# Output experts of a mixture block: another split between ScalarE and VectorE, and a later closing sum

**Profiler page.** The page is one execution under the profiler, slowest core; times in us unless marked ns, Lnnn a source line. Parts: engine busy times, 40 slices in busy tenths (PEclk is TensorE's granted clock), DMA queues, the critical chain, the costliest instruction groups (busy, mean ns, idle before and its releaser), DMA issues.

```text
span 305.8 us, 4134 instructions
## 1 busy us (share of the span) xinstructions
PE 251.3 (82%) x1250; PEld 176.4 (58%) x1250; DVE 224.6 (73%) x593; ACT 153.8 (50%) x390; POOL 162.6 (53%) x205
## 2 busy tenths in 40 slices
PE   1649799989869758779887997699999999979981
PEld 0526565555434527566445775486787868757750
DVE  7595677798536799684569878558667776878796
ACT  4125576556653323851528215265656565665761
POOL 5561078744674241493303454676667666663773
PEclk9995699999998999999999979899999999997997
DMA  6599100000000000000000000000000000000000
GB/s 197 107 291 290 29 4 0 0 2 0 1 0 2 0 0 0 2 1 1 2 0 0 2 0 2 0 0 1 0 2 2 0 0 3 0 0 17 20 17 18
DMA packets 16183, 7.76 MB, mean 25 GB/s; under 512 B 3041, under 2 KB 16033, under 8 KB 16161
## 3 DMA queue, kind: packets, MB, share of 16 engines
q1 hardware_dynamic: 14737, 6.40, 8.4%
q10 hardware_dynamic: 1424, 1.10, 1.2%
HBM read 6.97 MB, written 0.52 MB: 25 GB/s over the span
## 4 chain that ended last, share of the span: by engine, by line
PE 45%; DVE 32%; POOL 9%; ACT 6%; issue 4%; DMA 2%; SPq 1%; DVEq 0%; POOLq 0%; ACTq 0%
PE PS L1128 6%; PE PS L1129 6%; PE PS L1130 6%; PE PS L705 4%; POOL PT L396 4%; DVE ACO L1595 4%; PE PS L831 2%; PE PS L784 2%; POOL ACP L453 2%; PE PS L1153 2%; PE PS L817 2%; DVE ACD L1592 2%; DVE hmx L1517 2%; DMA rows_b<-in_L_xattn_bv 2%; DVE mx L1281 2%
## 5 line engine op out<-in xcount | busy, mean ns | idle before, releaser
L453 POOL TENSOR_TENSOR ACP<-ACP,YS 128x384 f32<-128x384 f32 x48 | 48.5, 1011 | 17.2 <-ACT YS L671 14.7
L671 ACT ACTIVATE YS<-PS,RW 128x384 f32<-128x384 f32 (+2 forms) x96 | 39.9, 472 | 29.9 <-PE PS L1130 24.8
L1592 DVE SCALAR_TENSOR_TENSOR ACD<-PS,RW,ACD 128x128 f32<-128x128 f32 (+2 forms) x88 | 41.4, 471 | 9.3 <-PE PS L1130 6.8
L1128 PE MATMUL PS<-WEh,XTh 128*128 128x512 f32 x96 | 42.7, 444 | 2.6 <-ACT YS L671 2.0
L396 POOL TENSOR_SCALAR PT<-PT 128x512 f32<-128x512 f32 x40 | 25.2, 630 | 28.8 <-ACT PT L540 26.8
L1129 PE MATMUL PS<-WEl,XTh 128*128 128x512 f32 x96 | 39.1, 408 | 0.0
L1130 PE MATMUL PS<-WEh,XTl 128*128 128x512 f32 x96 | 38.9, 406 | 0.0
L1281 DVE TENSOR_REDUCE mx<-PS 128x4 f32<-128x616 f32 x32 | 24.6, 793 | 11.3 <-PE PS L784 11.0
L540 ACT ACTIVATE PT<-PS 128x512 f32<-128x512 f32 x40 | 22.4, 597 | 10.2 <-PE PS L817 9.5
L1128 PEld LDWEIGHTS PS<-WEh,XTh 128*128 128x128 f32 x96 | 18.9, 197 | 7.1 <-ACT YS L671 2.4
L671 ACT ACTIVATE YS<-PS,RWO 128x128 f32<-128x128 f32 x64 | 18.3, 368 | 7.6 <-PE PS L1130 7.5
(11 more groups left out here) (292 smaller groups left out, 574.1 us busy)
## 6 DMA issues: line engine op xcount, KB each, us to landing
WE<-in_L_ffn_q_proj SPq DMA_DIRECT2D x4, 256.0 KB, 4.8
WE<-in_L_ffn_k_proj SPq DMA_DIRECT2D x4, 256.0 KB, 4.9
WE<-in_L_ffn_v_proj SPq DMA_DIRECT2D x4, 256.0 KB, 4.8
OE<-in_L_ffn_o_proj SPq DMA_DIRECT2D x4, 256.0 KB, 4.9
X<-in_x SPq DMA_DIRECT2D x2, 256.0 KB, 3.1
WL<-in_L_xattn_W_f ACTq DMA_DIRECT2D x1, 512.0 KB, 4.9
out<-X SPq DMA_DIRECT2D x8, 64.0 KB, 1.5
WL<-in_L_xattn_W_f ACTq DMA_DIRECT2D x1, 256.0 KB, 5.1
```

The lines of the kernel that those rows point to most:

```text
L453: added = pool.tensor_tensor(acc, first, part(e), ALU.add)
L671: last = act.activation(YS[:, slot, base + off:base + off + z - a], bank(2 + n % RING, z - a, off), ACT.Copy, scale=w[:, t, e:e + 1])
L1128: pe.matmul(bank(k), xh, wh, start=True, stop=False)
L1592: ins = v.scalar_tensor_tensor(acc, src, w, acc, ALU.mult, ALU.add)
```

**Timings so far.**

| what | value |
|---|---|
| median of 3 runs | 307.52 us (306.49 to 308.5) |
| the profiled execution, its own time | 307.57 us |
| its span | 305.8 us |
| PE busy | 251.3 us (82%) |
| DVE busy | 224.6 us (73%) |
| POOL busy | 162.6 us (53%) |
| ACT busy | 153.8 us (50%) |
| granted clock, 270 to 280 us | 0.83 |
| granted clock, 285 to 295 us | 1.00 |
| VectorE's closing add (L1613), 8 of them | 413 ns each |
| ScalarE's exponential of tile 7 (L688), start | 277.96 us |
| the closing adds' starts, tiles 3 to 7 | 288.70, 292.31, 296.10, 299.85, 303.58 us |
| one output product in the chain, three matmuls | 0.70 us |
| value products of tile 7 (L1138) in the chain | 1.05 us |

**Reference program.**

```python
rw = _gating(hidden_states, sim_matrix, gates).reshape(b, t, E)      # E = 16 experts
q = jnp.einsum('btc,ech,bte->bth', hidden_states, q_proj, rw)
k = jnp.einsum('btc,ech,bte->bth', hidden_states, k_proj, rw)
v = jnp.einsum('btc,ech,bte->bth', hidden_states, v_proj, rw)
scores = jnp.einsum('bqh,bkh->bqk', q, k) * scale
scores = jnp.where(causal[None], scores, -jnp.inf)
attn = jax.nn.softmax(scores, axis=-1)
ao = jnp.einsum('bqk,bkh->bqh', attn, v)
out = jnp.einsum('bth,ehc,bte->btc', ao, o_proj, rw)                 # the change acts here
x = x + out
```

**Modification.** Of the eight products of two neighbouring output tiles ScalarE now weights five: quads 0, 2 and 3 of an even tile, 1 and 3 of an odd one. VectorE weights the other three. In tile 7 ScalarE takes quads 0 and 1 and VectorE 2 and 3. With three quads on ScalarE, GpSimd adds three pieces of 128x512 and then the two halves, and VectorE adds the last two pieces of 128 columns; with two it is as before. ACO has two halves, and VectorE closes tile t after the second product of tile t + 1. TensorE's waits for banks follow the new split (`taken`).

```diff
@@ -108,6 +108,24 @@
                 out.append((4 * g + e, a, z, p - c * CHUNK))
                 p += z - a
             return out
+
+        def on_scalar(n):
+
+            if n < FIRST_OUT:
+                return n % 2 == 0
+            t, g = divmod(n - FIRST_OUT, 4)
+            if t == NT - 1:
+                return g < 2
+            return g != 1 if t % 2 == 0 else g in (1, 3)
+
+        def taken(n):
+
+            mine = [m for m in range(n + 1) if on_scalar(m) == on_scalar(n)]
+            return len(mine)
+
+        def scalar_quads(t):
+
+            return [g for g in range(4) if on_scalar(FIRST_OUT + 4 * t + g)]
 
         def attention_at(n, offset):
 
@@ -261,7 +279,7 @@
         QKVN = sb("QKVN", [R, NT, QKV])
         qkT = sb("qkT", [R, 2, NT * R])
         PO = sb("PO", [R, 2, T])
-        ACO = sb("ACO", [R, C])
+        ACO = sb("ACO", [R, 2, C])
         cmx = sb("cmx", [R, NT])
         cnm = sb("cnm", [R, NT])
         cden = sb("cden", [R, NT])
@@ -458,13 +476,23 @@
                             link(added)
             for t in range(NT):
                 po = PO[:, t % 2, :]
-                pool.wait_ge(S("y_act"), FIRST_OUT // 2 + 2 * t + 2)
+                quads = scalar_quads(t)
                 if t >= 2:
                     pool.wait_ge(S("out_ready"), t - 1)
-                pool.tensor_tensor(po, YS[:, t % 2, 0:CHUNK], YS[:, t % 2, CHUNK:2 * CHUNK], ALU.add).then_inc(S("y_sum"), 1)
-                pool.wait_ge(S("y_sum"), 2 * NT + t + 1)
-                link(pool.tensor_tensor(po[:, 0:2 * C], po[:, 0:2 * C], po[:, 2 * C:4 * C], ALU.add))
-                pool.tensor_tensor(po[:, 0:C], po[:, 0:C], po[:, C:2 * C], ALU.add).then_inc(S("o_sum"), 1)
+                for k in range(1, len(quads)):
+                    pool.wait_ge(S("y_act"), taken(FIRST_OUT + 4 * t + quads[k]))
+                    first = YS[:, t % 2, 0:CHUNK] if k == 1 else po
+                    added = pool.tensor_tensor(po, first, YS[:, t % 2, k * CHUNK:(k + 1) * CHUNK], ALU.add)
+                    if k == len(quads) - 1:
+                        added.then_inc(S("y_sum"), 1)
+                        pool.wait_ge(S("y_sum"), 2 * NT + t + 1)
+                    else:
+                        link(added)
+                halves = pool.tensor_tensor(po[:, 0:2 * C], po[:, 0:2 * C], po[:, 2 * C:4 * C], ALU.add)
+                if len(quads) == 2:
+                    link(halves)
+                    halves = pool.tensor_tensor(po[:, 0:C], po[:, 0:C], po[:, C:2 * C], ALU.add)
+                halves.then_inc(S("o_sum"), 1)
 
 
         @block.scalar
@@ -663,9 +691,10 @@
                     if c == 0 and t:
                         act.wait_ge(S("y_sum"), 2 * t + slot - 1)
                 else:
-                    slot, w, base = t % 2, RWO, g // 2 * CHUNK
+                    order = scalar_quads(t).index(g)
+                    slot, w, base = t % 2, RWO, order * CHUNK
                     act.wait_ge(S("rwo"), t + 1)
-                    if g == 0:
+                    if order == 0:
                         act.wait_ge(S("y_sum"), 2 * NT + t - 1)
                 for e, a, z, off in segments(n):
                     last = act.activation(YS[:, slot, base + off:base + off + z - a], bank(2 + n % RING, z - a, off), ACT.Copy,
@@ -673,7 +702,7 @@
                 last.then_inc(S("y_act"), 1)
 
             for n in range(NPROD):
-                if n % 2 == 0:
+                if on_scalar(n):
                     weighted_copy(n)
                 t = attention_at(n, 4)
                 if t is not None:
@@ -1108,7 +1137,7 @@
                 t, g, c = product_of(n)
                 k = 2 + n % RING
                 if n >= RING:
-                    pe.wait_ge(S("y_dve") if n % 2 else S("y_act"), (n - RING) // 2 + 1)
+                    pe.wait_ge(S("y_act") if on_scalar(n - RING) else S("y_dve"), taken(n - RING))
                 tile = slice(t * R, (t + 1) * R)
                 if c is not None:
                     j = 3 * g + c
@@ -1591,27 +1620,36 @@
                         else:
                             ins = v.scalar_tensor_tensor(acc, src, w, acc, ALU.mult, ALU.add)
                     else:
-                        prev = X[:, t, :] if e == 4 else ACO[:, :]
-                        ins = v.scalar_tensor_tensor(ACO[:, :], src, RWO[:, t, e:e + 1], prev, ALU.mult, ALU.add)
+                        first = min(q for q in range(4) if not on_scalar(FIRST_OUT + 4 * t + q))
+                        prev = X[:, t, :] if e == 4 * first else ACO[:, t % 2, :]
+                        ins = v.scalar_tensor_tensor(ACO[:, t % 2, :], src, RWO[:, t, e:e + 1], prev, ALU.mult, ALU.add)
                     if e == parts[-1][0]:
                         ins.then_inc(S("y_dve"), 1)
-                        v.wait_ge(S("y_dve"), n // 2 + 1)
+                        v.wait_ge(S("y_dve"), taken(n))
                     else:
                         link(ins)
 
+            def finish_tile(t):
+
+                po = PO[:, t % 2, :]
+                v.wait_ge(S("o_sum"), t + 1)
+                if len(scalar_quads(t)) > 2:
+                    link(v.tensor_tensor(ACO[:, t % 2, :], ACO[:, t % 2, :], po[:, C:2 * C], ALU.add))
+                v.tensor_tensor(X[:, t, :], ACO[:, t % 2, :], po[:, 0:C], ALU.add).then_inc(S("out_ready"), 1)
+                v.wait_ge(S("out_ready"), t + 1)
+
             for n in range(NPROD):
-                if n % 2:
+                if not on_scalar(n):
                     weighted_sum(n)
                 if n < FIRST_OUT and n % PER_TILE == PER_TILE - 1:
                     t = n // PER_TILE
                     v.wait_ge(S("y_sum"), 2 * t + 2)
                     v.tensor_tensor(QKVN[:, t, :], ACD[:, :], ACP[:, t % 2, :], ALU.add).then_inc(S("qkvn"), 1)
                     v.wait_ge(S("qkvn"), t + 1)
-                if n >= FIRST_OUT and n % 4 == 3:
-                    t = (n - FIRST_OUT) // 4
-                    v.wait_ge(S("o_sum"), t + 1)
-                    v.tensor_tensor(X[:, t, :], ACO[:, :], PO[:, t % 2, 0:C], ALU.add).then_inc(S("out_ready"), 1)
-                    v.wait_ge(S("out_ready"), t + 1)
+                if n > FIRST_OUT + 4 and n % 4 == 1:
+                    finish_tile((n - FIRST_OUT) // 4 - 1)
+                if n == NPROD - 1:
+                    finish_tile(NT - 1)
                 t = attention_at(n, 5)
                 if t is not None:
                     q = t % TB
```

**Outcome.** Slower: a run takes 0.79% more time than it did.

The kernel after the change takes 309.53 us (median of 22 runs, 307.77 to 311.45), the kernel before 307.53 us (22 runs, 305.32 to 309.72). The ratio is 1.0079, 95% interval 1.0054 to 1.0104: slower by 0.8%. The profiled execution took 310.18 us with a span of 308.3 us.

The account below looks back on a forecast made before the run. The prediction took GpSimd as the new bound, at 5.9 us per two tiles against 7.4 before. The second half was to end at 302.5 against 303.87 us, 1.4 less; with a little from the first half, 305.9 us, range 303.6 to 308.2.

Parts of the forecast that it names:

- Balance of busy time: Output products, per two tiles: VectorE 5.8, ScalarE 5.8 and GpSimd 5.9 us, against 7.4 before; the bound passes to GpSimd.
- The price of the closing adds: Second half of the output products: VectorE, after waiting for GpSimd, closes tile 6 in 0.7 us and tile 7 in 0.3.
- GpSimd's time for tiles 3 to 6: Second half: GpSimd begins tile 3's sum near 286.6 us and takes 11.8 us for four tiles, to 298.4.
- The first half: Under the last tile's attention: PE's 1.8 us wait goes, exponential 0.5 us sooner, one more ScalarE copy of 1.15; counted as nothing.
- The named way to slower: ScalarE's extra copies delay PCT, PE idles about 2 us, its clock halves: 3.1 us more, about 309.3 us; slower by over 1%: 0.09.

**Why the prediction was wrong.**

Forecast were 305.9 us and most likely a change within 1%, from output products done 1.4 us sooner; measured are 309.53 us, against 307.53 before. The output stretch (ScalarE's first copy of an output product to the end of the last closing add) grew by 1.1 us, from 35.8 to 36.9, where the forecast had 34.4. The time is 3.6 us above the forecast: 2.4 us lie in this stretch and are accounted for below, the other 1.2 us stay open.

**The main cause.** The new split makes the kernel slower. With the even split put back and the later closing kept, the kernel takes 305.55 us, 0.9908 of the kernel before, and the output stretch 32.9 us; with the new split they are 309.53 and 36.9 us. The split saves VectorE four products (6.2 us at 1.54 us each), and spends more than that on what ties VectorE to GpSimd: closing adds that stand still while a GpSimd add runs, and waits for GpSimd's longer sums, in program order ahead of work that was ready.

The sum for VectorE in the output stretch, new split against old, both with late closing: less 6.2 us for four products; plus 1.3 us for four more closing adds of 0.33 us; plus 4.9 us of waits for GpSimd (1.09 + 1.69 + 2.12), none in the other kernel; plus 4.3 - 0.9 = 3.4 us of standing in closing adds; plus 0.8 us in the scaling of the output gates. That is 4.2 us, and 4.0 were measured.

**Balance of busy time: near as a sum, wrong as a bound.** I set the three engines near 5.9 us per two tiles and took GpSimd as the new bound. Its instructions cost what was forecast (1.29, 0.73 and 0.46 us), and VectorE did wait for its sum of tile 6 (2.12 us). But the three do not run independently: GpSimd itself waited 1.37 us on a chain that began with VectorE standing behind it.

**The price of the closing adds: the step that failed.** I priced tile 6's two closing adds at 0.7 us. They took 2.07 us, because GpSimd began tile 7's first add 0.14 us ahead of them. With GpSimd held back there, both took 0.29 us and the stretch fell from 36.9 to 35.5 us. With one operand of each closing add from tile 2 on in PSUM, each of these nine took 0.3 us, six of them while a GpSimd add of 128x512 ran, and the stretch fell to 34.4 us. The warning was in the profile of before: the closing add had a mean of 413 ns, with 292 ns as its median and 667 as its longest. Those of 0.6 us ran against GpSimd:

```profile
291.54 1.29 POOL L464 TENSOR_TENSOR PO<-YS 128x512 f32<-128x512 f32 x1
...
292.31 0.67 DVE L1613 TENSOR_TENSOR X<-ACO,PO 128x128 f32<-128x128 f32 x1
```

This is the timeline of the kernel before: GpSimd ends at 292.83 us, VectorE at 292.98. I took the mean as the price and did not ask what made it uneven. The Trainium skill's page "SBUF — State Buffer", section "Who interferes with whom", has the rule: "A DVE instruction with two SBUF inputs contends with a GpSimd instruction that reads SBUF", and one with at most one SBUF input (outside two modes that use both ports) does not. The traces agree with both halves: tile 6's first closing add took 1.26 us with two SBUF inputs and 0.30 us with one, each inside GpSimd's add for tile 7.

**GpSimd's time for tiles 3 to 6: too short as well.** Forecast 11.8 us, measured 287.25 to 300.78, 13.5 us; it began 0.7 us earlier in the stretch than forecast. 1.37 us of it is a wait for ScalarE, which waited for a product, which waited for a bank that VectorE freed late, after standing still in tile 2's closing add (1.37 us). With that add reading PSUM the wait was 0.27 us. So the same cause came back on another engine: 1.0 us later for GpSimd's end (1.7 less 0.7) and 1.4 us more for tile 6's closing add up to the miss of 2.4 us in this stretch.

**The first half (tiles 0 to 3, under the last tile's attention) as zero: near in its sum, and by luck.** VectorE began tile 4 at 21.0 us of the stretch, against 21.2 before, with tile 3's closing add (0.3 us) now still to come. But the late closing had gained 3.2 us there (18.0 us with the old split), 0.3 of them by that postponed add: VectorE's waits for GpSimd's sums went, and so did the slow clock. The score exponential came 1.1 us sooner (8.8 us into the stretch, 9.9 before), where I allowed 0.5. The split took 3.0 us back: the waits of 1.09 and 1.69 us for the first two sums, three instructions held behind GpSimd (by 1.0, 0.8 and 1.1 us) and two more closing adds (0.65), less two products (3.1), 3.2 us by this sum. Two effects of about 3 us each, neither of which I had priced, cancelled.

**The named way to slower came in its first step only.** It was that ScalarE's extra copies would hold back its copy of PCT (the last tile's attention weights, transposed, which the value products read), that TensorE would idle some 2 us and that its clock would fall. TensorE did stand 1.52 us for that copy, where it had not waited before:

```profile
282.69 1.16 PE L1167 MATMUL PS<-PCT,QKVN 128*128 128x128 f32 x8 [1.52 <-ACT PCT L724]
```

But the copy itself started 12.5 us into the stretch, against 13.4 before (11.7 with the old split and the late closing), and the granted clock stayed at full, so the 3.1 us that this path was priced at did not come. The windows of the kernel before, then of the one after (granted clock third from the end):

```profile
275.00:280.00 5.00, 5.00 (x13) 3.37 (x14) 4.11 (x13) 1.75 (x6) 1.80 (x3) 0.66 0.04 13
```

```profile
275.00:280.00 5.00, 4.07 (x19) 2.92 (x18) 3.63 (x11) 1.89 (x8) 1.19 (x2) 1.00 0.04 13
280.00:285.00 5.00, 3.48 (x19) 2.69 (x19) 3.13 (x7) 4.09 (x16) 4.61 (x5) 1.00 0.01 3
```

**What the last tile's order left.** VectorE stood idle 2.12 us ahead of tile 6's closing with work at hand. With tile 6 closed after the last two products the stretch was 34.4 us. Together with the adds that read PSUM it was 33.25 us, 3.65 us less than 36.9 and 0.35 us above the old split with the late closing. The old split with adds that read PSUM was not run, so what the split costs at best is not shown.

**Open.** The ratio of 1.0079 is 2.4 us, the output stretch holds 1.1 us of them. The kernel before with its accumulator doubled in size ran at 0.9986 [0.9948, 1.0024], so the place of the tiles is not seen to cost the rest; what does isn't settled. In the two profiles it lies ahead of the stretch, which begins at 268.06 us before and 269.46 us after; but in the kernel with the larger accumulator it begins at 270.53 us. The new split without the late closing was not run either: its 4.0 us are its cost on top of the late closing.

**What to carry to other kernels.**

When work is moved from VectorE to a path that ends in GpSimd, count what then ties the two together: a VectorE add with both operands in SBUF, released by the end of a GpSimd instruction, runs into the next one where that is ready, and can cost its whole length (1.26 us here for an add of 0.29). Give such an add an operand in PSUM, or place it where GpSimd idles, and put products that are ready ahead of a closing that waits. A group whose mean lies well above its median (413 and 292 ns here) is a reason to look at its long ones before using the mean as a price.

**What the runs showed of the hardware.**

- VectorE's 128x128 add took 0.29 us alone and up to 1.39 us while a GpSimd add of 128x512 ran. In the kernel with GpSimd's last sum held back, tile 2's closing add still took this long:

```profile
287.70 1.39 DVE L1638 TENSOR_TENSOR X<-ACO,PO 128x128 f32<-128x128 f32 x1
```

- The one that began first was not held. In the kernel before, a closing add on VectorE began at 288.70 us and took 0.29 us; GpSimd's add began 0.04 us behind it and took 1.41 us, where seven others took 1.26 to 1.30:

```profile
288.70 0.29 DVE L1613 TENSOR_TENSOR X<-ACO,PO 128x128 f32<-128x128 f32 x1 [0.45 <-POOL PO L467]
...
288.74 1.41 POOL L464 TENSOR_TENSOR PO<-YS 128x512 f32<-128x512 f32 x1
```

- A scaling of only 16 columns (the output gates, SBUF to SBUF) was held too: 1.02 us against 0.23. The Trainium skill's page "SBUF — State Buffer", section "Who interferes with whom", says that `tensor_scalar` can enter a mode that takes the ports shared with GpSimd. The trace agrees that it can be held; which mode it ran in no run here shows.
- TensorE's clock: in the kernel before, and again in that kernel with the larger accumulator, TensorE stood 1.8 us ahead of the last tile's scores, which then took 1.70 and 1.92 us; the granted clock averaged 0.66 and 0.75 in the 5 us around them, part of it at the lower level (1.2 GHz). Behind a wait of 1.05 us, in the kernel with the old split and late closing, the clock stayed at full (2.4 GHz) and the scores took 1.10 us.
